# Output-weight product split in two around the encoder transposes, one weight load issued earlier, two small steps moved

**Profile.** How to read it: one execution, slowest core, us unless ns; L and a number is a source line. 1 busy time by engine, 2 the same in 40 slices (tenths; PEclk the granted TensorE clock), 3 DMA queues, 4 the chain that set the end, 5 groups by cost and what they waited for, 6 DMA issues and landing times.

```text
span 342.7 us, 7116 instructions
## 1 busy us (share of the span) xinstructions
PE 327.7 (96%) x2316; PEld 283.1 (83%) x2316; DVE 249.8 (73%) x752; ACT 201.7 (59%) x408; POOL 206.2 (60%) x350
## 2 busy tenths in 40 slices
PE   8899999999999999999999999989999999999980
PEld 6588868998998989989989989977789886777750
DVE  5799787866785877877877776766944665577873
ACT  3477255559669578678677777575853345323520
POOL 5001258787777976785795786637674336136782
PEclk9999999999999999999999999999999999999996
DMA  7999977333232232322322300009700000000897
GB/s 273 263 305 360 359 213 231 95 93 106 79 100 87 63 124 64 111 76 61 112 74 64 93 2 2 0 6 343 245 3 0 0 2 0 0 2 1 309 393 280
DMA packets 40950, 42.79 MB, mean 125 GB/s; under 512 B 3261, under 2 KB 32061, under 8 KB 40914
## 3 DMA queue, kind: packets, MB, share of 16 engines
q1 hardware_dynamic: 38960, 40.19, 35.9%
q10 hardware_dynamic: 1666, 1.49, 1.4%
q0 software_dynamic: 288, 0.66, 0.7%
HBM read 32.18 MB, written 8.39 MB: 118 GB/s over the span
## 4 chain that ended last, share of the span: by engine, by line
PE 68%; POOL 11%; issue 7%; ACT 6%; DMA 3%; DVE 3%; POOLq 0%; ACTq 0%; DVEq 0%
PE psum L463 16%; PE psum L464 15%; PE psum L465 15%; PE psum L1773 4%; PE psum L2038 3%; POOL hT_lo L608 3%; PE psum L1804 3%; DMA encw<-in_enc,rowi 2%; PE psum L1753 2%; PE psum L1841 2%; POOL X L613 2%; ACT th L1334 2%; POOL r2all L619 1%; PE psum L1662 1%; PE psum L1987 1%
## 5 line engine op out<-in xcount | busy, mean ns | idle before, releaser
L463 PE MATMUL psum<-GW_hi,hT_hi 128*128 128x292 f32 (+1 forms) x256 | 78.7, 307 | 0.1
L465 PE MATMUL psum<-GW_lo,hT_hi 128*128 128x292 f32 (+1 forms) x256 | 73.9, 289 | 0.0
L464 PE MATMUL psum<-GW_hi,hT_lo 128*128 128x292 f32 (+1 forms) x256 | 73.9, 289 | 0.0
L613 POOL TENSOR_TENSOR X<-X,th 128x512 f32<-128x512 f32 x32 | 38.7, 1210 | 29.3 <-ACT th L1334 29.3
L463 PEld LDWEIGHTS psum<-GW_hi,hT_hi 128*128 128x128 f32 x256 | 48.4, 189 | 1.5 <-issue 1.1
L464 PEld LDWEIGHTS psum<-GW_hi,hT_lo 128*128 128x128 f32 x256 | 48.3, 189 | 0.1
L465 PEld LDWEIGHTS psum<-GW_lo,hT_hi 128*128 128x128 f32 x256 | 48.1, 188 | 0.0
L608 POOL TENSOR_TENSOR hT_lo<-xT,hT_hi 128x512 fp32r<-128x512 f32 x30 | 39.4, 1314 | 2.0 <-DVE stack L992 2.0
L981 DVE BATCH_NORM_STATS2 st<-X 128x6 f32<-128x512 f32 x32 | 22.2, 693 | 25.0 <-POOL X L613 25.0
L463 PE MATMUL psum<-xhT_hi,w_hi 128*128 128x256 f32 x128 | 37.8, 296 | 0.8 <-issue 0.5
L464 PE MATMUL psum<-xhT_hi,w_lo 128*128 128x256 f32 x128 | 36.1, 282 | 0.0
(11 more groups left out here) (320 smaller groups left out, 905.8 us busy)
## 6 DMA issues: line engine op xcount, KB each, us to landing
xT<-in_xT SPq DMA_DIRECT2D x32, 256.0 KB, 2.7
X<-in_x SPq DMA_DIRECT2D x32, 256.0 KB, 3.5
out<-ost SPq DMA_DIRECT2D x32, 256.0 KB, 2.8
WhhT<-in_WhhT SPq DMA_DIRECT2D x1, 3072.0 KB, 13.6
WihT<-in_WihT SPq DMA_DIRECT2D x4, 768.0 KB, 7.4
Wo<-in_wo ACTq DMA_DIRECT2D x4, 256.0 KB, 4.8
WvpT<-in_WvpT SPq DMA_DIRECT2D x4, 256.0 KB, 5.6
WaT<-in_WaT SPq DMA_DIRECT2D x1, 1024.0 KB, 11.7
```

The lines of the kernel that those rows point to most:

```text
L463: pe.matmul(out, w_hi, m_hi, start=start, stop=False)
L464: pe.matmul(out, w_lo, m_hi, start=False, stop=False)
L465: return pe.matmul(out, w_hi, m_lo, start=False, stop=stop)
L613: pool.tensor_tensor(tile_x(r), tile_x(r), halves(th[:, :]), ALU.add).then_inc(S("x2"), 1)
```

**Starting point.**

- median of 3 runs: 343.96 us (343.36 to 345.85)
- profiled execution: 344.47 us, span 342.7 us
- PE busy: 327.7 us, 96% of the span
- DVE, ACT, POOL busy: 249.8, 201.7, 206.2 us
- granted TensorE clock: 0.99 of full speed
- share of PE in the chain that ended last: 68%
- second half of `Wc2_raw` (line 501) issued: 16.09 us
- first key product starts / step 0 starts on PE: 20.13 us / 33.02 us

**Task.**

```python
# part 1: cross attention; h = layernorm(x), enc = ctx_1024
score   = einsum('nqh,hk,nlk->nql', h, W_a, enc)      # only a window of keys counts
align   = softmax(where(mask, -1e9, score)) * gauss
context = einsum('nql,nlh->nqh', align, enc)
x = x + tanh(concatenate([context, h]) @ W_c.T)       # W_c is 512 x 1024
# part 2: slot mixer on layernorm(x)
slot_mean = slot_init.mean(axis=0)                    # same for every row
h     = gelu(concatenate([x, slot_mean]) @ w1 + b1)
alpha = softmax of the top 8 of 64 of (h @ w2 + b2) / (abs(tau) + 0.1)
slots = GRU(alpha-weighted mean of x), self attention, layernorm
x = x + (alpha @ (slots @ wvp + bvp)) @ wo + bo       # wvp @ wo does not depend on x
```

**Modification.** Chunk 3 of the product of wvp and wo is split: output columns c = 0 and 1 are multiplied ahead of the turn of the windows, c = 2 and 3 behind it (before, all four stood behind it). The second half of `Wc2_raw` is issued when WaT has landed, not when the gather has. The sum `wcs` is taken by one add of two chunks against two (128x1024) and one add of 128x512, in place of three adds of 128x512 in a row. The slot mean, which stood ahead of that sum on DVE, stands behind the statistics of row tiles 0 and 1. In the steps, ACT copies the turned alpha out of PSUM ahead of the high part of x, not behind it.

```diff
-SUMS_DONE, SLOT_MEAN_DONE, CHUNKS_DONE, LOW_WC1 = 6, 7, 8, 8
+SUMS_DONE, CHUNKS_DONE, LOW_WC1, SLOT_MEAN_DONE = 6, 7, 7, 8 + KC
...
+    region("a4", cursor["a1"])
+    G_pair = place("G_pair", [P, 2, D], F32, "a4")
...
-        sp.wait_ge(S("encw"), 16 * NG)
+        sp.wait_ge(S("in_wa"), 16)
         sp.dma_start(Wc2_raw[:, 2:KC, :], chunks("WcT", KC + 2, 2)).then_inc(S("in_wc2"), 16)
...
-        v.wait_ge(S("in_misc"), 16 * 4)
-        v.wait_ge(S("const"), 5)
-        link(v.tensor_reduce(slotmean[:, :], slotT[:, :, :], AX.X, ALU.add), "rt")
-        v.tensor_scalar(smz[:, :, 0:1], slotmean[:, :].unsqueeze(2), 1.0 / NS, None, ALU.mult).then_inc(S("v_prep"), 1)
         v.wait_ge(S("in_wc2"), 32)
-        link(v.tensor_tensor(wcs[:, :], Wc2_raw[:, 0, :], Wc2_raw[:, 1, :], ALU.add), "rt")
-        link(v.tensor_tensor(wcs[:, :], wcs[:, :], Wc2_raw[:, 2, :], ALU.add), "rt")
-        v.tensor_tensor(wcs[:, :], wcs[:, :], Wc2_raw[:, 3, :], ALU.add).then_inc(S("v_prep"), 1)
+        link(v.tensor_tensor(G_pair[:, :, :], Wc2_raw[:, 0:2, :], Wc2_raw[:, 2:KC, :], ALU.add), "rt")
+        v.tensor_tensor(wcs[:, :], G_pair[:, 0, :], G_pair[:, 1, :], ALU.add).then_inc(S("v_prep"), 1)
...
         stats1(0)
         stats1(1)
+        v.wait_ge(S("in_misc"), 16 * 4)
+        v.wait_ge(S("const"), 5)
+        link(v.tensor_reduce(slotmean[:, :], slotT[:, :, :], AX.X, ALU.add), "rt")
+        v.tensor_scalar(smz[:, :, 0:1], slotmean[:, :].unsqueeze(2), 1.0 / NS, None, ALU.mult).then_inc(S("v_prep"), 1)
         low_values(1)
...
                 tanh_of(s - 1)
+            for b in range(NB):
+                if b % 2 and SLOT_STEP[b] + 1 == s:
+                    turned_alpha(b, trX)
             if live(s + 2):
                 high_x(s + 2)
...
             for b in range(NB):
-                if b % 2 and SLOT_STEP[b] + 1 == s:
-                    turned_alpha(b, trX)
...
             for c in range(KC):
+                if k == KC - 1 and c == KC // 2:
+                    turn_windows()
...
-            if k == KC - 2:
-                turn_windows()
```

**After the run.** Change in run time: -0.29%.

The changed kernel took 343.52 us (median, 342.48 to 344.26) against 344.43 us for the kernel before on the same chips (343.36 to 345.85; 21 runs each). The ratio is 0.9971 with an interval of 0.9961 to 0.9981, which is 1.0 us (0.65 to 1.35). The three runs shown ahead of the prediction had their median at 343.96 us, low for this kernel. The profiled executions took 344.47 us before and 343.45 us after.

A forecast was written before the change was run, and what follows sets the result against it. The prediction took TensorE (96% busy) to bound the kernel nearly everywhere. Its terms summed to 0.4 to 0.9 us; 343.96 less about 0.55 gave 343.4 us, 8 times in 10 between 342.5 and 344.4.

The forecast's parts named there:

- TensorE's idle 0.94 us before the transposes is filled with six matmuls of 1.36 us: After chunk 2, TensorE idles until the gathered windows land; half of chunk 3 goes there, so the key product could start 0.94 us earlier.
- The transposes are pushed back by about 0.3 us: Ahead of step 0 on TensorE: the six matmuls fill the gap and delay the window transposes by about 0.3 us.
- VectorE's chain loses 0.52 us by the slot mean, 0.16 us of wait, and nothing by the sum: Ahead of step 0: slot mean with scaling leaves, Wc1T wait goes by a load some 1.2 us sooner, two adds cost as three.
- Step 0 comes 0.3 to 0.6 us sooner: Net gain at the start of step 0, after VectorE's savings and 0.3 us lost to the late windows.
- The moved slot mean fits into VectorE's wait for POOL of 0.79 us: On VectorE ahead of the first softmax: the moved slot mean fits into the 0.79 us wait for POOL.
- The moved copy of alpha gives 0.3 us: The reordered copy of alpha can remove the 0.3 us that TensorE waits for it once.
- The other side: the earlier load shares the DMA engines with the gather: Ahead of step 0: load competes with the gather's last packets, pair add waits; transposes and VectorE's chain about 0.7 us later, 344.7 us.

**Why the prediction was right, and which terms were mis-sized.**

The prediction was a small gain, 343.4 us with 342.5 to 344.4; 343.52 us was measured. The direction and the time held, but the gain had been put at 0.4 to 0.9 us and measured 1.0 us (0.65 to 1.35), from a kernel before that stood at 344.43 us over 21 runs and not at 343.96.

The main cause is two waits of TensorE that got shorter, one ahead of step 0 of the pipeline and one in its step 17.

Ahead of step 0 two chains have to be done, TensorE's key and centring products and VectorE's low parts, and they end together: in the kernel before VectorE finished at 34.04 us the part that TensorE took up at 34.10. The change shortens both. From the start of the window transposes to step 0 it takes 15.63 us instead of 16.64. With the split of chunk 3 alone it was 16.23 us and the kernel's ratio 1.0010; with everything ahead of step 0 except the split it was 16.62 us and the ratio 0.9996. Part of that is only moved, since half of chunk 3 now lies ahead of the transposes. From the start of chunk 2, which the change does not touch, to step 0 it took 20.14 us instead of 20.89 in the two compared profiles, and 20.3 instead of 20.7 us on average (five profiles with all that acts ahead of step 0, four without the split): about 0.4 us gained.

In step 17 ScalarE empties the transposed alpha out of its PSUM bank 0.5 us sooner, and TensorE's row transposes follow: 0.49 to 0.52 us in all six traces that have the move, none in the four others that lack it.

The two make 0.9 us, inside the measured 0.65 to 1.35. The traces show both gains; the timed runs do not settle their shares. The changed kernel without the split had a ratio of 0.9969, no worse than the changed kernel with its 0.9971 and, in a second measurement, 0.9964. The copy of alpha moved alone had 0.9988 (0.9967 to 1.0009). The whole change without that move gave 1.0016 (0.9992 to 1.0040) and 0.9977 (0.9955 to 0.9998) in two measurements. So what the split in particular is worth is shown by the traces only, and from few of them.

Some of the agreement with the trace is luck. The profile of the changed kernel leads by 1.24 us at step 0, of which 0.49 us was already there at chunk 2. It leads by 1.73 us at the last output tile but one, and then loses 0.6 us up to the end, where ScalarE waited for an earlier store to land. That last stretch takes 8.8 to 9.8 us in the eleven profiles. The prediction counted neither.

Point by point:

- **TensorE's idle 0.94 us before the transposes is filled with six matmuls of 1.36 us.** Right where the gap exists; the wait is gone and the key product starts 2.63 us behind the transposes' start, not 3.92. In one of the four profiles without the split the windows had landed in time and there was no gap, and there the stretch from chunk 2 to step 0 was 0.35 us shorter than with the split (19.79 against 20.14 us).
- **The transposes are pushed back by about 0.3 us.** Right for the two compared profiles, too small on average. Counted from the start of chunk 2 the transposes came at 4.25 us before and at 4.51 us after, 0.26 us later. Over all profiles the means are 4.09 us without the split (four) and 4.65 us with it (seven), 0.56 us, because the gap that the six matmuls fill is not always there and was once outlasted.
- **VectorE's chain loses 0.52 us by the slot mean, 0.16 us of wait, and nothing by the sum.** The slot mean was right: with it put back the chain was 0.53 us longer and step 0 came 0.40 us later behind the transposes. The wait for the weights went, 0.24 us with its overlap. That the sum costs the same in two adds as in three was wrong: 128x1024 took 1.22 us, so the sum took 1.95 us from the start of its first add to the end of its last, against 2.13. The three make 0.94 of the 0.97 us by which the chain got shorter, where 0.7 had been counted. The weights' load was also issued 1.64 us sooner (14.86 us against 16.50), not 1.2. The Trainium skill, page "VectorE: DVE Perf Modes", section "The TRN2 errata — SBUF-src ops pay a fixed extra latency per instruction", says that one large tile pays the fixed part once where many small ones pay it each; the 1.22 us against 0.68 and 0.69 us for two halves agrees.
- **Step 0 comes 0.3 to 0.6 us sooner.** Right on average (0.4 us from chunk 2 to step 0), and a little low for the two compared profiles (0.75 us).
- **The moved slot mean fits into VectorE's wait for POOL of 0.79 us.** Right: 0.25 us of that wait are left.
- **The moved copy of alpha gives 0.3 us.** The mechanism was right and the size was off: it gave 0.49 to 0.52 us. In the kernel before the pause stands in the timeline twice, once on the transposes' weight load and once on the transposes themselves (from 138 to 143.5 us):

```profile
141.45 0.42 PEld L1804 LDWEIGHTS psum<-ident,xh 128*128 128x128 f32 x4 [0.49 <-issue]
141.48 0.63 PE L1804 MATMUL psum<-ident,xh 128*128 128x128 f32 x4 [0.31 <-ACT alT L1355]
```

The prediction read the second line. The first is the same pause counted from the end of the weight load before it, and its 0.49 us are what the move gave.

- **The other side: the earlier load shares the DMA engines with the gather.** Not shown. With the load issued at 14.35 to 15.94 us TensorE waited for the gather behind the six matmuls in one of five profiles, 0.76 us, with the transposes at 17.30 us. The Trainium skill, page "DMA: Bandwidth & Descriptors", section "Queues, rings and completion order", says that each engine takes turns between its queues packet by packet, by which such a load would slow the gather; one profile in five does not show that it did, since the gather's landing also moved by over 1 us (15.13 to 16.28 us) where the load came behind it.

The mis-sized terms cancelled in part: the transposes cost 0.3 us more on average than counted, and the sum, the wait and the copy brought 0.5 us more. The total was nearer than its terms, and the forecast time of 343.4 us came as near as it did partly because it was counted down from 343.96 us, 0.5 us below the median of 21 runs.

**What to carry to other kernels.**

Before filling an idle stretch of one engine, find the next place where it meets another engine and ask which was late there: where two chains ended within 0.1 us of each other, filling a gap of 0.94 us in one of them alone brought step 0 0.15 us nearer to chunk 2, and both cuts together brought it 0.75 us nearer. An engine's order inside a step is worth a look of its own: put the copy that frees a PSUM bank ahead of work that is needed later. For changes of under 1 us, count from an event inside the trace that lies ahead of everything that was changed (here the start of chunk 2; the transposes themselves had moved), look at the last stretch as well, and repeat the profile, since the start of the work and its last stores move by as much as the change.

**What the runs showed of the hardware.**

The same instructions with the same loads ahead of them began chunk 2 at anything between 11.47 and 12.55 us in eleven profiles, and the window gather, where its landing can be read from the load that waits for it, landed at 15.13, 15.97, 16.09 and 16.28 us. Behind that, the program ran like a clock: from the transposes to step 0 the five profiles of kernels with the split, the moved slot mean and the two-step sum differ by 0.04 us (15.61 to 15.65), the four without the split by 0.02 us (16.62 to 16.64), and a lead once won changed by no more than 0.06 us over 15 steps. The end was loose again: from the last output tile but one on ScalarE to the end of the span the eleven profiles took 8.8 to 9.8 us, the longest where ScalarE waited 0.97 us for a store to land.
